# Sixteen plain attention rounds instead of fourteen, whole keys for all blocks but the first, and the second norm's rows on GpSimd

### What does this kernel compute?

```python
def block_0(x):                                # per image, 8 heads of 16 channels
    attn = einsum("bijnd,bijnpqd->bijnpq", q * hd ** -0.5, k_neighbours) + bias
    y = x + (softmax(attn) @ v_neighbours @ proj_w + proj_b) * gate
    return layernorm(y) * ln_g + ln_b

def block_1(s):                                # s = norm(t), per image of 1024 tokens
    h = tanh(q[:, :, None, :] + k[:, None, :, :] + bh)      # 1024 x 1024 x 32 hidden units
    a = softmax(einsum("biju,u->bij", h, Wa[:, 0]) + ba[0])
    return einsum("bij,bjd->bid", a, s)

t = tokens(block_0(x))
t = t + block_1(norm(t))
t = t + experts(norm(t))                       # 8 experts, top-1 routing, capacity 320
```

### What does the change do?

`RS` goes from 14 to 16: rounds 14 and 15 join the plain loop, with the statistics of rows 4 to 6 and the first query and key products of image 1. The other 16 rounds are placed anew. All blocks but block 0 take whole keys, and the keys of tokens 512 to 1023 are made at step 1, not 10. The normed rows of a block move from VectorE to GpSimd, and the phases behind them come one step later.

```diff
-RS = 14
+RS = 16
-BEGIN = dict(zip(range(RS, NR), [-5, -3] + [4 + 4 * k for k in range(8)] + [36 + 3 * k for k in range(8)]))
-ROWS_STEPS = (4, 5, 6)
-ENTRY = 1
-NORM_1 = 0
-KEYS_1, TOKENS_2, KEYS_2 = 10, 56, 59
+BEGIN = dict(zip(range(RS, NR), [2, 4] + [6 + 3 * k for k in range(12)] + [42, 44]))
+FIRST = -5
+ROWS_STEPS = (3, 4, 5)
+ENTRY = 8
+KEYS_1, TOKENS_2, KEYS_2 = 1, 46, 47
-GROUPS = []
-for _img in range(B):
-    for _half in range(2):
-        for _k in range(BPH):
-            GROUPS.append(Group(_img * BPI + _k, _half, len(GROUPS) and GROUPS[-1].last + 1, CH // 2))
-    for _k in range(BPH, BPI):
-        GROUPS.append(Group(_img * BPI + _k, None, GROUPS[-1].last + 1, CH))
+GROUPS = [Group(0, 0, 0, CH // 2), Group(0, 1, CH // 2, CH // 2)] + [Group(p, None, CH * p, CH) for p in range(1, NB)]
+NEW_KEYS = [0, CH // 2, T // 2]
-    img, keys_3 = T // 2, project_step(NB - 1) + 9
-    gate = lambda u: -10 if u < 4 * BPH else KEYS_1 if u < img else KEYS_2 if u < img + 4 * BPH else keys_3
+    gate = lambda u: FIRST if u < NEW_KEYS[1] else KEYS_1 if u < NEW_KEYS[2] else project_step(NB - 1) + 9
...
@@ gpsimd
+            def normed(p):
+                r = rec[p % 2]
+                pool.wait_ge(sy_ready, p + 1)
+                nc.gpsimd.tensor_scalar(r[:, 0:C], r[:, C:2 * C], mv[:, 0:1], sy[:, :], ALU.subtract,
+                                        ALU.mult).then_inc(xn_ready, 1)
...
@@ tensor
+            query_key_rows("wqe", 2, 2, q_done)
+            query_key_rows("wqo", 2, 3, q_done)
+            query_key_rows("wk", 2, 4, k_done)
...
                 if t == KEYS_1:
-                    pe.wait_ge(n_ready, NG * (RPI + 2))
+                    pe.wait_ge(q_ready, 6)
                     turn_tokens(1, 2)
                     query_columns(1, 3)
-                    key_half(1, 2)
...
+                    key_half(1, 5)
-                p = query_block(t, 7)
+                p = query_block(t, 8)
                 if p is not None:
                     turn_normed(t, p)
...
@@ vector
+                if p:
+                    dve.wait_ge(xn_ready, p)
                 link(nc.vector.bn_stats(stats[:, :], r[:, C:2 * C]))
...
                 rsqrt_one(nc, link, sy[:, :], sv[:, :], sw[:, :])
+                dve.sem_inc(sy_ready, 1)
                 nc.vector.tensor_copy(r[:, 2 * C + NE:2 * C + NE + 1], c_("ids", p, p + 1))
-                nc.vector.tensor_scalar(r[:, 0:C], r[:, C:2 * C], mv[:, 0:1], sy[:, :], ALU.subtract,
-                                        ALU.mult).then_inc(xn_ready, 1)
...
-                if t == NORM_1:
-                    dve.wait_ge(y_ready, BS)
-                    row_stats(4, 7)
-                    scale_late(t, 4, 7)
...
+                if t == FIRST + 3:
+                    dve.wait_ge(y_ready, BS)
                     row_stats(7, 8)
                     scale_late(t, 7, 8)
```

More of the change, by code:

```diff
@@ L228, in project_step @@
     t = values_step(2 * j + 1) + 3
-    while t - 8 in PEND:
+    while t - 9 in PEND:
         t += 1
@@ L278, in misc_uses @@
     n = sum((sums_step(j) < t) + (spread_step(j) < t) + (project_step(j) < t) for j in range(BS, NB))
-    return n + sum(PEND[p] + 1 + k < t for p in range(NB) for k in (7, 8, 9))
+    return n + sum(PEND[p] + 1 + k < t for p in range(NB) for k in (8, 9, 10))
 def program(nc, cst_d, xT_d, x_d, top_d, inner_d, bottom_d, w1_d, w2_d, b2_d, xbuf_d, out_d):
@@ L354, in program @@
         g1 = pm[:, 0:L // 2]
-        pmh = sb("pmh", [P, BPH, HL])
-        nmh = sb("nmh", [P, BPH])
+        pmh = sb("pmh", [P, 1, HL])
+        nmh = sb("nmh", [P, 1])
         nml = sb("nml", [P, 1])
@@ L409, in program @@
         tT_done, tT_ready = sem("tT_done"), sem("tT_ready")
-        k5_done = sem("k5_done")
         k4_done, k4_ready, q4_done, q4_ready = sem("k4_done"), sem("k4_ready"), sem("q4_done"), sem("q4_ready")
@@ L413, in program @@
         least_ready, pm_ready = sem("least_ready"), sem("pm_ready")
-        xn_ready, oh_ready, slot_ready = sem("xn_ready"), sem("oh_ready"), sem("slot_ready")
+        sy_ready, xn_ready, oh_ready, slot_ready = sem("sy_ready"), sem("xn_ready"), sem("oh_ready"), sem("slot_ready")
         blank_ready, blank_st, ld_b2 = sem("blank_ready"), sem("blank_st"), sem("ld_b2")
@@ L424, in program @@
         dve_chain, pool_chain = sem("dve_chain"), sem("pool_chain")
-        END = T + 13
+        END = T + 14
         middle, late_rows = project_step(11), project_step(NB - 1)
-        SCALES = (NORM_1, NORM_1 + 3, project_step(7) + 1, project_step(7) + 2,
+        SCALES = (FIRST + 3, FIRST + 4,
                   middle + 2, middle + 8, late_rows + 1, late_rows + 4)
@@ L454, in keys_whole @@
             return GROUPS[GROUP_AT[u]].half is None
-        NEW_KEYS = [0, 4 * BPH, T // 2, T // 2 + 4 * BPH]
+        KEYS_NEEDED = [1, 2, 4]
         def pool_part(u, n):
@@ L461, in pool_part @@
             if g.half is not None:
-                return (0, HL) if n < (6 if g.block < BPI else 4 if late_rows + 2 <= u - 3 <= late_rows + 6 else 5) else (0, 0)
+                return (0, HL) if n < 6 else (0, 0)
             if g.block < BPI:
@@ L572, in _ @@
             normal_rows(1, 0, 4)
+            scale_rows(2, 4, 7)
+            weigh_rows("lng", ALU.mult, 4, 7)
+            weigh_rows("lnb", ALU.add, 4, 7, done=True)
             def key_query_sums(u):
@@ L579, in key_query_sums @@
                 if u in NEW_KEYS:
-                    pool.wait_ge(k4_ready, 1 + NEW_KEYS.index(u))
-                    pool.wait_ge(q4_ready, 1 + NEW_KEYS.index(u))
+                    pool.wait_ge(k4_ready, KEYS_NEEDED[NEW_KEYS.index(u)])
+                    pool.wait_ge(q4_ready, KEYS_NEEDED[NEW_KEYS.index(u)])
                 for n, (at, k0, keys, m, _, _) in enumerate(tiles_of_unit(u)):
@@ L596, in scatter @@
                                              oob_is_err=False).then_inc(scattered[i % 2], 16)
-            for t in range(begin(RS), END):
-                p = query_block(t, 11)
+            for t in range(FIRST, END):
+                p = query_block(t, 12)
                 if p is not None:
@@ L603, in _ @@
                     key_query_sums(u)
[L604 to L608, removed]
+                if t == FIRST + 2:
                     normal_rows(2, 4, 7)
+                p = query_block(t, 6)
+                if p is not None:
+                    normed(p)
                 if t == middle + 4:
@@ L889, in energies @@
                 for at, _, keys, _, row, c in (tiles if keys_whole(t) else tiles[half * QPG:(half + 1) * QPG]):
-                    to, at = (half, at + half * HL) if keys_whole(t) else (g.block % 2, at)
+                    to, at = (half, at + half * HL) if keys_whole(t) else (n % 2, at)
                     last = nc.tensor.matmul(bank(to)[c * U:(c + 1) * U, :],
@@ L939, in _ @@
                     if rho == RPI:
+                        pe.wait_ge(k_ready, 3)
+                        pe.wait_ge(q4_ready, 2)
+                    if rho == RPI + 3:
                         pe.wait_ge(q_ready, 8)
+                    if rho == RPI + 4:
                         pe.wait_ge(k_ready, 4)
[L942 to L946, removed]
                     score_pair(rho, 0)
@@ L950, in _ @@
                     score_pair(rho, 1)
-                if t == begin(RS):
+                if t == FIRST:
                     sums(BS - 1)
-                if t == begin(RS) + 1:
+                if t == FIRST + 1:
                     spread(BS - 1)
-                if t == begin(RS) + 2:
+                if t == FIRST + 2:
                     project(BS - 1)
@@ L960, in _ @@
                 if t == ENTRY:
[L961 to L972, removed]
+                    pe.wait_ge(n_ready, NG * (RPI + 3))
+                    query_key_rows("wqe", 3, 2, q_done)
+                    query_key_rows("wqo", 3, 3, q_done)
+                if t == ENTRY + 3:
+                    pe.wait_ge(n_ready, NG * (RPI + 4))
+                    query_key_rows("wk", 3, 2, k_done)
                 if t in ROWS_STEPS:
-                    pe.wait_ge(turn_copied, turn_uses(t))
+                    if turn_uses(t):
+                        pe.wait_ge(turn_copied, turn_uses(t))
                     value_rows(3 + ROWS_STEPS.index(t), 4).then_inc(turn_done, 1)
@@ L985, in _ @@
                 if t == KEYS_1:
-                    pe.wait_ge(n_ready, NG * (RPI + 2))
+                    pe.wait_ge(q_ready, 6)
                     turn_tokens(1, 2)
                     query_columns(1, 3)
-                    key_half(1, 2)
-                if t == NEW_KEYS[1] - DEPTH + 1:
                     pe.wait_ge(dve_sums, NEW_KEYS[1])
-                    nc.tensor.matmul(bank(5), c_("wx4"), xT[:, 512:1024], start=True, stop=True).then_inc(k5_done, 1)
+                    key_half(1, 5)
                 if t == TOKENS_2:
-                    pe.wait_ge(n_ready, NG * (NR - 1))
+                    pe.wait_ge(n_ready, NG * NR)
                     turn_tokens(2, 3)
```

(70 more changed lines are left out.)

### What does the profiler show before the change?

How to read it: one execution, slowest core, us unless ns; L and a number is a source line. 1 busy time by engine, 2 the same in 40 slices (tenths; PEclk the granted TensorE clock), 3 DMA queues, 4 the chain that set the end, 5 groups by cost and what they waited for, 6 DMA issues and landing times.

```text
span 758.4 us, 12536 instructions
## 1 busy us (share of the span) xinstructions
PE 588.0 (78%) x4514; PEld 279.6 (37%) x4514; DVE 550.0 (73%) x1522; ACT 574.8 (76%) x365; POOL 517.1 (68%) x679
## 2 busy tenths in 40 slices
PE   6998788697896786987788765756766669677994
PEld 3665524232343342333333221112322223226883
DVE  2677578776678767897967788867787889763255
ACT  3675587989998867888777776999997899970441
POOL 1002599899996656787867696999667788641364
PEclk9998869799999988998999696899898989797998
DMA  8500010100000000000000700000000000000500
GB/s 311 176 1 2 1 56 1 36 21 2 1 5 12 12 4 9 8 5 8 4 2 12 292 12 0 8 1 4 4 12 12 10 9 12 1 9 8 150 19 29
DMA packets 14109, 24.33 MB, mean 32 GB/s; under 512 B 1296, under 2 KB 11058, under 8 KB 13024
## 3 DMA queue, kind: packets, MB, share of 16 engines
q1 hardware_dynamic: 12640, 20.63, 8.0%
q0 software_dynamic: 1408, 2.91, 1.1%
HBM read 16.79 MB, written 7.37 MB: 32 GB/s over the span
## 4 chain that ended last, share of the span: by engine, by line
PE 36%; DVE 33%; POOL 12%; issue 11%; ACT 6%; DVEq 1%; DMA 1%; POOLq 0%; SPq 0%; ACTq 0%
PE ps L891 13%; DVE front L1420 11%; POOL front L585 11%; ACT front L1150 5%; PE ps L740 3%; PE ps L1062 3%; PE ps L1052 2%; DVE back L1238 2%; PE ps L692 2%; PE ps L721 2%; PE ps L902 2%; DVE back L1265 2%; DVE rec L1478 2%; PE ps L731 1%; DVE sw L147 1%
## 5 line engine op out<-in xcount | busy, mean ns | idle before, releaser
L585 POOL TENSOR_SCALAR front<-k,q 128x512 f32<-128x512 f32 (+1 forms) x571 | 438.1, 803 | 109.6 <-PE ps L891 99.0
L1150 ACT ACTIVATE front<-front 128x4096 f32<-128x4096 f32 x128 | 457.7, 3609 | 59.7 <-DVE front L1420 33.8
L891 PE MATMUL ps<-front,cst 128*32 128x512 f32 x2048 | 286.2, 670 | 37.5 <-ACT front L1150 29.8
L1420 DVE TENSOR_SCALAR front<-ps,q 128x512 f32<-128x512 f32 (+1 forms) x293 | 220.5, 801 | 21.3 <-PE ps L891 15.5
L891 PEld LDWEIGHTS ps<-front,cst 128*32 128x32 f32 x2048 | 55.0, 117 | 147.0 <-issue 96.2
L1094 ACT ACTIVATE back<-back,mn 128x320 f32<-128x320 f32 (+1 forms) x128 | 62.6, 537 | 31.6 <-DVE mn L1238 31.6
L1238 DVE CUSTOM_DVE_ANT_0 back<-ps,back 128x320 f32<-128x320 f32 (+1 forms) x128 | 54.1, 468 | 14.6 <-PE ps L692 13.3
L547 POOL TENSOR_SCALAR y_all<-y_all,mvs,lny 128x128 f32<-128x128 f32 x15 | 11.7, 792 | 60.1 <-DVEq L1392 59.8
L1454 DVE COPY ptm<-ps 128x512 f32<-128x512 f32 x32 | 22.0, 688 | 35.1 <-PE ps L902 34.5
L692 PE MATMUL ps<-conv 32*128 32x320 f32 (+1 forms) x256 | 42.2, 503 | 5.5 <-DVE mn L1238 5.3
L1265 DVE COPY back<-ps 128x512 f32<-128x512 f32 x48 | 33.1, 689 | 17.3 <-PE ps L731 10.6
(11 more groups left out here) (147 smaller groups left out, 662.8 us busy)
## 6 DMA issues: line engine op xcount, KB each, us to landing
back<-in_w SPq DMA_DIRECT2D x2, 2048.0 KB, 10.5
xbuf<-rec SPq DMA_DIRECT2D x1, 2720.0 KB, 21.1
back<-in_top SPq DMA_DIRECT2D x2, 1024.0 KB, 6.1
back<-in_bottom SPq DMA_DIRECT2D x2, 1024.0 KB, 6.0
front<-xbuf SPq DMA_DIRECT2D x2, 720.0 KB, 7.2
back<-in_inner SPq DMA_DIRECT2D x1, 1280.0 KB, 10.2
back<-in_b SPq DMA_DIRECT2D x1, 1280.0 KB, 15.7
xT<-in_xT SPq DMA_DIRECT2D x4, 256.0 KB, 6.0
```

The lines of the kernel that those rows point to most:

```text
L585: last = nc.gpsimd.tensor_scalar(ring[u % DEPTH][:, at + lo:at + hi], k4[:, img * L + k0 + lo:img * L + k0 + hi], q4[:, m:m + 1], 1.0, ALU ...
L891: last = nc.tensor.matmul(bank(to)[c * U:(c + 1) * U, :], c_("wa", U - QPG - QPG * row, 2 * U - QPG - QPG * row), ring[t % DEPTH][:, at:at ...
L1150: nc.scalar.activation(ring[t % DEPTH], ring[t % DEPTH], ACT.Tanh).then_inc(h_ready, 1)
L1420: last = nc.vector.tensor_scalar(ring[u % DEPTH][:, at + lo:at + keys], ps[:, base + k0 + lo:base + k0 + keys], q4[:, m:m + 1], None, ALU.add)
```

### How long did it take before?

| what | value |
|---|---|
| time, median of 3 runs | 755.99 us (755.61 to 756.29) |
| the profiled execution's own time | 760.21 us |
| its span | 758.4 us |
| mean granted TensorE clock | 0.89 |
| busy: TensorE, VectorE, ScalarE, GpSimd | 78%, 73%, 76%, 68% |
| shares of the chain that ended last: TensorE, VectorE, GpSimd, ScalarE | 36%, 33%, 12%, 6% |

### What was expected?

ScalarE's tanh (3.61 us a unit) was taken to bound only away from the rounds, with GpSimd's and VectorE's work last elsewhere. Start +8 us and units from 8 on -16 us sum to -8 us: 748 us, range 737 to 764 us.

### Did it help?

The edit saved 3.5% of the run time.

| what | before | after |
|---|---|---|
| time, median of 4 runs | 755.80 us (753.22 to 756.29) | 730.81 us (723.39 to 731.55) |
| span of the profiled execution | 758.4 us | 728.9 us |
| mean granted TensorE clock | 0.89 | 0.92 |
| start of the first tanh | 93.35 us | 107.44 us |
| from the start of the last tanh to the end | 85.9 us | 88.6 us |

The ratio is 0.965 (95% interval 0.959 to 0.972): 25 us faster, against 8 us predicted, and outside the range. The profiled execution of the kernel before was one of 760.2 us, so that differences between the two profiles add up to 29.5 us and not to 25.

What follows compares the result with a forecast made beforehand.

Steps and rivals of the forecast that it cites:

- Faster, and bound by ScalarE only away from the rounds: Over the tanh units: faster by over 0.2% at 0.62; ScalarE bounds at 3.9 to 4.3 us a unit without rounds.
- The start costs 8 us by unit 8: Before unit 8: two added plain rounds at about 5.0 us each, +10 us before the first unit, 8 us in all.
- 44 units among the rounds at 5.1 us and 76 at 3.95 us, and 5 us for keys: 529 us: From unit 8 on: 224 us, 300 us and 5 us for the second image's keys, 529 us, so -16 us.
- the 545 us that the prediction gave it: From unit 8 on in the kernel before: about 545 us for 120 units.
- Whole keys save GpSimd 0.61 us a unit: GpSimd's sums in whole-key units: 3.66 us in place of 4.27 us, which was above the tanh.
- VectorE loses 24 us of normed rows: From unit 8 on: sixteen normed rows of 1.50 us leave VectorE, 24 us in all; GpSimd has room for them.
- Two rounds fewer among the units, against denser places: From unit 8 on: two rounds fewer shorten it; against that, rounds come every three steps from step 6, not only 36.
- The way to the slower side (5.5 us a unit among the rounds, 766 us): Dense rounds stay bound by VectorE's waits, missing keys idle ScalarE at unit 4; 18 us comes back; slower 0.29.
- The tail within a microsecond: Behind the last unit: gains a microsecond at most, as GpSimd's row is shorter but adds a hop between engines.

### Why the direction was right and the size wrong

The kernel went from 755.8 to 730.8 us, 25 us faster. The main cause is whole keys, on top of the new places of the rounds. Putting half keys back in the changed kernel made it 744.2 us, 13 us slower; with the normed row and its readers also as before, the same step is from 728.9 to 755.7 us, 27 us. The moved normed row is a second cure for part of the same loss, not a second gain. Alone on the kernel before it gives 20 us (755.5 to 735.3), yet with whole keys in place undoing it costs nothing (728.9 against 730.8 us).

The starts of the tanh show where the time went. In the table each column adds one part; the normed row and its readers are as before in all but the last (us for a stretch of units, one profile each; the first is 4 us longer than its kernel's median, the second 6 us shorter).

| units | kernel before | + two plain rounds | + new places | + whole keys | + normed row on GpSimd (the changed kernel) |
|---|---|---|---|---|---|
| 8 to 32 | 104.6 | 99.6 | 102.3 | 102.0 | 104.0 |
| 32 to 44 | 69.3 | 64.4 | 78.1 | 61.0 | 65.8 |
| 44 to 52 | 41.2 | 41.2 | 39.0 | 40.8 | 39.6 |
| 52 to 76 | 126.4 | 119.1 | 106.9 | 103.9 | 99.4 |
| 76 to 96 | 75.4 | 75.1 | 74.5 | 72.3 | 72.2 |
| 96 to 112 | 67.8 | 67.3 | 66.8 | 59.1 | 58.2 |

With half keys the new places gained 12 us in units 52 to 76, where the rounds now have ended, and lost 14 us in units 32 to 44. Whole keys took 17 us off there, and 8 us off units 96 to 112. So a large part of what whole keys are worth is that the new places no longer cost. Whole keys at the old places were not run, so the two are not priced apart.

Point by point:

- **Faster, and bound by ScalarE only away from the rounds.** Right. From 500 to 620 us, ScalarE is busy all the time in the changed kernel, at 3.73 us a unit; among the rounds a unit takes longer.
- **The start costs 8 us by unit 8.** Too small: 15 us. The two plain rounds were forecast at 5.0 us each, from two copies of turned probabilities (one a round) in a window of 10 us. The copies stand 4.27 us apart there:

```profile
46.69 0.68 DVE L1257 COPY back<-ps 128x512 f32<-128x512 f32 x1
50.95 0.69 DVE L1257 COPY back<-ps 128x512 f32<-128x512 f32 x1 [0.43 <-PE ps L721]
```

The last copy came at 83.80 us in the kernel before and at 91.72 us in the changed one, so the two rounds cost 8 us, not 10. Another 6 us fell between the last copy and the first tanh. VectorE worked on the statistics of rows 4 to 6 there, from 92.3 to 95.3 and from 99.9 to 105.3 us, before it wrote its part of unit 0's sums, and ScalarE waited for those:

```profile
107.44 3.62 ACT L1149 ACTIVATE front<-front 128x4096 f32<-128x4096 f32 x1 [9.52 <-DVE front L1428]
```

- **44 units among the rounds at 5.1 us and 76 at 3.95 us, and 5 us for keys: 529 us.** This is the step that failed. Units 8 to 52 took 209.5 us (4.76 each), and from there to the end of the last tanh it was 288 us (3.79 each, keys included): 498 us, 31 us under the estimate. The kernel before took the 545 us that the prediction gave it. So the gain behind unit 8 was 47 us between the two profiles, not 16, and 15 of it paid for the start. Of the 47 us, 27 lie in units 52 to 76 and 10 in units 96 to 112.
- **Whole keys save GpSimd 0.61 us a unit.** A true difference of busy time, but not the gain. Units 8 to 32, where most half units of image 0 run, did not speed up at all (102.3 us with half keys, 102.0 us with whole keys, normed row as before). The gain lay behind them, in units 32 to 44 and 96 to 112. Half keys end four blocks within twelve units, and the four tails (softmax, product, norm, routing) then run into each other. That alone is not enough: with the same half keys and the rounds at their old places, units 32 to 44 took 64.4 us, against 78.1 us at the new places, where a round starts every three steps from step 6 on and not only from step 36 on. With the ends of image 1 spread evenly but its half tiles kept, units 96 to 112 took 59.9 us, but the 20 units ahead of them grew from 74.5 to 79.7 us, and the whole only went from 755.7 to 752.7 us, which is within the spread of the runs. So in image 1 the crowding decides where the loss falls, and half tiles beside a spread tail lose time too. How crowded ends, half tiles and dense rounds share the loss in image 0 was not tried.
- **VectorE loses 24 us of normed rows.** Not the gain. With whole keys, putting the rows back on VectorE and their readers one step earlier gave VectorE 32.3 us of rows and TensorE 46.2 us of waits in front of the turned row, and the kernel was as fast as without. On the kernel before, the same part was worth 20 us. Moving only the readers one step later gave 12 us of it. TensorE, which runs in order, then waited 1.9 us for the row and not 31.0, but the rows on VectorE also fell from 24.0 to 14.6 us, and 9.5 us of the gain lie in units 32 to 44, where TensorE had not waited for the row. Which of the two was the cost is open. The move to GpSimd gave another 8 us.
- **Two rounds fewer among the units, against denser places.** About even in the sum, but not in its parts. Two more plain rounds cost 2 to 4 us, and the new places alone gave 2 us or cost 5: the 12 us gained in units 52 to 76 against the 14 us lost in units 32 to 44. The earlier places also had all keys of image 1 ready before its first unit, which whole keys need.
- **The way to the slower side (5.5 us a unit among the rounds, 766 us).** It did not come. ScalarE did stand before the units that need the second keys (4.55 us before the one at 129.10 us), but the dense rounds ran at 4.76 us a unit. With half keys they did turn slow for a stretch: 6.5 us a unit from 32 to 44.
- **The tail within a microsecond.** It grew by 2.7 us, from 85.9 to 88.6 us. With the normed row and its readers as before it is 86.4 us, and with only the readers one step later in the kernel before it is 88.2 us, so most of the growth is that extra step behind the last unit.

### What carries over to other kernels?

Parts of a change that cure the same loss do not add: take each away from the finished kernel as well as adding it to the old one, since the same part gave 20 us in one layout and nothing in another, where 46 us of waits had come back. In a software pipeline, look at where block ends fall and what else is in flight there, and read the time by stretch: a change of places that came out even had gained 12 us in one stretch and lost 14 in another, and the 14 could be had back. If an in-order engine stands in front of a small result, first ask for it one step later; that was an edit of indices, worth 12 us before anything was moved. But check what else it changed before calling the wait the cause. And a window that two events fall in does not give their distance: that took 5.0 us for 4.27.

### What did the runs show of the hardware?

The normed row, 128 x 128 from SBUF to SBUF on VectorE, took 0.34 us where GpSimd was silent, and up to 3.4 us in the kernel before and 5.07 us beside a run of GpSimd sums, 25 in 16.69 us, in the kernel with half keys and evenly spread ends. The Trainium skill, SBUF — State Buffer, "Who interferes with whom", says that VectorE and GpSimd share a pair of ports, which one of them can hold alone for a whole instruction while the other is blocked. The trace agrees that the row is slow beside GpSimd, with one thing more: the row took far longer than one GpSimd sum, and ended with the run of sums (524.05 against 523.97 us). That back-to-back sums held VectorE off several times over is my reading of it. On GpSimd the same row took 0.79 us, all sixteen times in the changed kernel.

TensorE's granted clock fell behind these waits: after 5.26 us of standing, sixteen energies took 3.64 us at a granted clock of 0.50 (1.2 GHz) in place of 1.92 us at 1.00 (2.4 GHz). The Trainium skill, TensorE: Matmul & The Clock Gate, "HAM oscillation — how this bites in real kernels", tells of the same pattern, waits that leave the next matmuls at the lower clock; the trace agrees. From 130 to 640 us the mean granted clock was 0.89 in the kernel before, 0.91 with whole keys and the old norm, and 0.95 in the changed kernel. The last two take about the same time (728.9 and 730.8 us), so the clock by itself was not the bound there.
